# A transformer block on one core: batch period of 70 slots in place of 88, normalisations on ScalarE, row shifts in two bfloat16 parts

## The chip, the cores and the metric

The kernel runs on one core of a Trainium2 chip. The metric is the device time of the program in microseconds. Three runs of the kernel before gave 1015.95, 1017.95 and 1021.41 us, so the median is 1017.95 us.

## What is computed

The input is eight batches of 512 tokens with 128 features, in float32. A small product gives each batch six modulation vectors (`sa, ca, ga, sb, cb, gb`). Then, per batch:

```python
h = layernorm(x) * (1 + ca) + sa
q, k, v = rope(silu(h @ Wq)), rope(silu(h @ Wk)), h @ Wv       # 16 heads of 8
out = (tril(q @ k.T) @ v) * sigmoid(h @ Wg1 @ Wg2)             # linear attention, causal
x = x + ga * (layernorm(out) * ln_w + ln_b) @ Wo
h = layernorm(x) * (1 + cb) + sb
h = h + softmax(q2 @ k2.T / sqrt(8)) @ v2 @ w_proj             # q2, k2, v2 from layernorm(h)
z = layernorm(h) * ln2_w + ln2_b
e = argmax(z @ gate_w + gate_b)                                # one of eight experts per token
x = x + gb * (h + gelu(z @ w1[e]) @ w2[e])
```

## The kernel before, in words

The program is written by hand for each engine. A batch ("row" in the code) goes through five parts: `inputs` (first layer norm, the product for q, k and v, the rotation, transposes of q and k), `linear` (linear attention by four chunks of 128 tokens, its layer norm, `Wo`, the sum x1, its layer norm, the modulation h and its layer norm), `keys` (softmax queries and keys), the softmax itself, and `finish` (projection, layer norm, choice of expert, the scatter of the rows to DRAM by expert). After the eighth batch a loop over 40 tiles of 128 sorted tokens does the expert layers. It is not touched.

**The softmax** works on 64 tiles of 128 x 512 scores per batch, numbered `a` or `m`: four groups `g` of four heads, by four token tiles. Each tile is computed twice on TensorE. In the first pass (`max_scores`, L1081) VectorE takes each query's row maximum (L1495). In the second (`shifted_scores`, L1108) the score comes out transposed and already less that maximum, as the maximum sits in extra rows of the operand; ScalarE takes the exponential (L821) and `weighted_values` (L1124) multiplies it by the values. So that bfloat16 products are exact enough, q and k are split into three bfloat16 parts (`parts`, 0 to 2), which SyncE's queue stores to DRAM (seven stores, L486) and reads back in the packed layout, group by group (L507, L511). The maximum of a group is also split into three parts on VectorE (`split_maxima`, L1477 to L1483), transposed on TensorE (`shift_rows`, L1095), copied by ScalarE (L813), and put into its rows of `q_pairs` by four DMAs of SyncE's queue (L526), which the second pass waits for at m = 0, 16, 32 and 48.

**What sets the order.** `softmax_row` on TensorE, ScalarE and VectorE walks through slots `s`. In slot s the tile a = s is in its first pass, tile m = s - LAG_S2 in its second, and the values follow LAG_PV slots later. The other parts of neighbouring batches are generators ("stages") that issue their next piece when the slot number reaches the constants at the top of the file. Each engine works its own list in that order, and a piece waits for a semaphore where it depends on another engine. In the loop a call does the softmax of batch i, `finish(i-1)`, `linear(i+1)`, `keys(i+1)` and `inputs(i+2)`. It covers slots 12 to 99, which is 88 slots per batch: the next batch's first 12 maxima lie in slots 88 to 99, and none in slots 64 to 87; exponentials lie in slots 24 to 87. Banks 0 and 1 of PSUM hold the first pass's tiles in turn, banks 2 and 3 the second pass's, so that tile a waits for the taking of tile a - 2.

```python
LAG_S2 = 16 + 8;  LAG_PV = 12;  SHIFT = 18
CHUNK_AT, UNIT_AT, ATTEND_AT = (85, 93, 14, 22), (0, 3), (94, 15, 23, 31)
LN_X_AT, T_X_AT, QKV_AT, GATE_AT, ROPE_AT, T_QK_AT = 58, 65, (67, 68, 69, 70), 72, 74, 80
```

**Layer norm** is spread over two engines: VectorE takes the statistics (`variances`, L1259 to L1273), GpSimd the power -0.5 (`rsqrt`, L599), and VectorE normalises four tiles of 128 x 128 (`normalize`, L1280). There are five per batch (x, linear attention, x1, h, and the one in `finish`). **The rotation**: VectorE multiplies by cos (L1343), GpSimd by sin (`cross`, L646), VectorE adds (L1350). **Splitting**: ScalarE rounds part 0 (L772), VectorE takes the rest (L1393), GpSimd makes part 1 (L618) and part 2 (L621). **Carrying**: ScalarE copies h and x1 aside for `finish` (`carry`, L796, L798). **SyncE's queue** in a softmax row sends shift 0 and 1, the load for `finish` and of the next x, shift 2, the next modulation, shift 3, and then `pack` (stores and group loads) of the next batch. **GpSimd** also makes the blocks of q (`query_blocks`, L607) for the units of linear attention (TensorE L902, VectorE L1302), modulates h (L630, L634) and scatters (L666).

Of the kernel before, what the change touches and what calls it, by code (L numbers as in the profile page):

```python
# [34 lines left out]
DVE_STEPS = 80  # L35
# [13 lines left out]
P_AT, PROJ_AT, LN2_AT, T2_AT, LOGITS_AT, ROUTE_AT, COUNT_AT = 14, 16, 18, 25, 27, 28, 32  # L49
VALUES_AT = 19  # L50
CARRY_AT = 33
LN_SLOTS = 4

CHUNK_AT, UNIT_AT, ATTEND_AT = (85, 93, 14, 22), (0, 3), (94, 15, 23, 31)
LN_ATTN_AT, T_ATTN_AT, OUT_AT, X1_AT, LN_X1_AT, LN_H_AT, T_H_AT = 34, 40, 42, 43, 45, 53, 59

KEY_AT = (61, 62)

LN_X_AT, T_X_AT, QKV_AT, GATE_AT, ROPE_AT, T_QK_AT = 58, 65, (67, 68, 69, 70), 72, 74, 80
# [25 lines left out]
PARTS = 3  # L85
SLICES = 8
# [17 lines left out]
for _name, _n in (("ident", P), ("causal", P), ("blockdiag", P), ("half_mask", HEADS // 2), ("cos", 4 * HD),  # L104
                  ("sin", 4 * HD), ("first_three", 1), ("rank", E), ("ones", P),
# [7 lines left out]
def constants(tokens):  # L113
# [20 lines left out]
    put("first_three", p % HD < PARTS)  # L134
# [11 lines left out]
def build(nc, a, out, scratch, slots):  # L146
# [8 lines left out]
    with ExitStack() as ctx:  # L155
# [30 lines left out]
        stats = sb("stats", [P, NT, 6])  # L186
        moments = sb("moments", [P, 3, NT])
        vareps = sb("vareps", [P, NT])
        rstd = sb("rstd", [P, NT])
# [8 lines left out]
        x1_gated = after_silu[:, 1].rearrange("p (t n) -> p t n", n=P)  # L198
        x1_kept = sb("x1_kept", [P, NT, P])
# [3 lines left out]
        pT = sb("pT", [P, S])  # L203
        rot = sb("rot", [P, NT, 2 * P])
# [28 lines left out]
        shift = sb("shift", [P, HG, NT, HJ, PARTS], BF16)  # L233
        shift_rest = sb("shift_rest", [P, NT, HJ])
        shiftT = sb("shiftT", [PARTS * HJ, 2, S], BF16)
# [66 lines left out]
        var_ready = sem("var_ready")  # L302
        rstd_ready = sem("rstd_ready")
# [11 lines left out]
        silu_ready = sem("silu_ready")  # L315
        rot_ready = sem("rot_ready")
# [13 lines left out]
        carried = sem("carried")  # L330
# [5 lines left out]
        rest_ready = sem("rest_ready")  # L336
        parts_ready = sem("parts_ready")
# [74 lines left out]
        def input_bank(row):  # L412

            return 2 if is_row(row, 0) or is_row(row, 1) else 0
# [9 lines left out]
        def _(sp):  # L424
# [54 lines left out]
            def pack(row, core):  # L479

                if core is None:
                    sp.wait_ge(aux_stored, 48)
# [18 lines left out]
                if core is None:  # L501
                    sp.wait_ge(zero_rows, 16)
# [11 lines left out]
            def softmax_row(i, has_before, has_inputs, has_next):  # L514
                for g in range(HG):
# [3 lines left out]
                    if g == 2 and has_inputs:  # L519
                        next_x(i + 2)  # L520
# [1100 lines left out]
```

## Time and profile before

| | us |
|---|---|
| median of three runs | 1017.95 |
| the profiled execution | 1016.16 |
| its span | 1013.9 |
| PE busy | 814.0 |
| DVE busy | 686.4 |
| ACT busy | 452.0 |
| POOL busy | 285.6 |

The profile's engines are PE (TensorE matmuls), PEld (its weight loads), DVE (VectorE), ACT (ScalarE), POOL (GpSimd) and SP (SyncE). A line such as L1495 is that line of the kernel. A group of instructions is given with its count, its busy time in us and the mean ns of one, then the idle time before them and what ended it. Ends of matmuls are modelled, so a PE that is busy isn't a PE at its peak. A granted clock of 1.00 is 2.4 GHz.

### The profile page before, as it was taken

How to read it: one execution, taken by the hardware profiler on the slowest of the kernel's cores; microseconds unless marked ns; L12 is line 12 of the kernel's file. 1: busy time of each engine (PE TensorE's matmuls, PEld its weight loads, DVE VectorE, ACT ScalarE, POOL GpSimd, SP SyncE). 2: the span in 40 equal slices, each digit the busy share in tenths (PEclk: the TensorE clock that was granted, in tenths of full speed). 3: DMA queues.
4: the chain of work that ended last, by engine and by line, in shares of the span. 5: the costliest groups of instructions: out<-in, count | busy, mean ns of one | idle time of the engine just before them, and what ended most of it. 6: DMA issues, size and time to landing. Idle time of an engine off the chain costs nothing.

```text
span 1013.9 us, 18985 instructions
## 1 busy us (share of the span) xinstructions
PE 814.0 (80%) x6050; PEld 378.2 (37%) x6051; DVE 686.4 (68%) x1812; ACT 452.0 (45%) x866; POOL 285.6 (28%) x285
## 2 busy tenths in 40 slices
PE   4625688897889788978998899889988878935996
PEld 1312242343234323332334233423342232225996
DVE  3444887289848984898579857985798388342443
ACT  2002026814581458145814572457235727704663
POOL 2322202412341134113421332133213111022564
PEclk9767899999999999999999999999999999967998
DMA  4104000310131013101310231023101311065441
GB/s 127 59 18 138 8 2 20 114 34 3 62 112 35 1 60 114 31 1 60 104 41 1 60 100 45 1 60 94 52 1 43 96 52 43 2 213 140 128 127 58
DMA packets 60557, 62.38 MB, mean 62 GB/s; under 512 B 8243, under 2 KB 56136, under 8 KB 60512
## 3 DMA queue, kind: packets, MB, share of 16 engines
q1 hardware_dynamic: 56608, 52.60, 17.6%
q0 software_dynamic: 3328, 8.41, 2.3%
q10 hardware_dynamic: 576, 0.79, 0.3%
q8 instruction: 26, 0.43, 0.2%
q14 instruction: 19, 0.16, 0.1%
HBM read 35.96 MB, written 23.84 MB: 59 GB/s over the span
## 4 chain that ended last, share of the span: by engine, by line
PE 32%; DVE 30%; issue 23%; POOL 8%; ACT 5%; DMA 1%; DVEq 1%; POOLq 0%; SPq 0%; ACTq 0%
DVE negmax L1495 13%; PE bank L902 5%; PE bank L1124 5%; PE bank L1108 4%; PE bank L1081 4%; POOL out L715 4%; PE bank L925 3%; DVE norm L1280 3%; DVE scores_m L1302 3%; DVE stats L1259 3%; PE bank L884 2%; ACT exps L821 2%; PE bank L954 1%; PE bank L930 1%; PE bank L1024 1%
## 5 line engine op out<-in xcount | busy, mean ns | idle before, releaser
L821 ACT ACTIVATE exps<-bank 128x512 f32<-128x512 f32 x512 | 295.8, 597 | 222.9 <-PE bank L1108 219.9
L1495 DVE TENSOR_REDUCE negmax<-bank 128x1 f32<-128x512 f32 x512 | 335.7, 683 | 32.0 <-PE bank L1081 30.9
L1081 PE MATMUL bank<-k_packed,q_pairs 128*128 128x512 bf16 x512 | 198.5, 396 | 76.3 <-DVE negmax L1495 68.2
L1108 PE MATMUL bank<-q_pairs,k_packed 128*128 128x512 bf16 x512 | 188.9, 383 | 5.5 <-ACT exps L821 3.8
L599 POOL TENSOR_TENSOR rstd<-vareps,minus_half 128x4 f32<-128x4 f32 x40 | 40.7, 1019 | 488.1 <-DVE vareps L1273 488.1
L1124 PE MATMUL bank<-exps,vones 128*32 128x256 f32 x2048 | 162.5, 390 | 15.0 <-ACT yT L826 15.0
L1081 PEld LDWEIGHTS bank<-k_packed,q_pairs 128*128 128x128 bf16 x512 | 48.0, 97 | 240.4 <-DVE negmax L1495 196.8
L1302 DVE TENSOR_TENSOR scores_m<-bank,table 128x1024 f32<-128x1024 f32 x64 | 78.1, 1222 | 20.4 <-PE bank L902 19.8
L1124 PEld LDWEIGHTS bank<-exps,vones 128*32 128x32 f32 x2048 | 41.5, 108 | 112.2 <-issue 59.0
L1108 PEld LDWEIGHTS bank<-q_pairs,k_packed 128*128 128x128 bf16 x512 | 50.5, 100 | 77.0 <-ACT exps L821 40.4
L902 PE MATMUL bank<-q_blocks,kT 64*128 64x512 f32 x256 | 74.6, 667 | 4.1 <-POOL q_blocks L607 2.0
L607 POOL TENSOR_TENSOR q_blocks<-qT,table 128x1024 f32<-128x1024 f32 x32 | 59.7, 1896 | 39.4 <-ACT qT L754 39.4
L1401 DVE RECIPROCAL recip<-bank 128x16 f32<-128x16 f32 x32 | 8.1, 252 | 75.0 <-PE bank L1024 75.0
L826 ACT ACTIVATE yT<-bank 128x512 f32<-128x512 f32 x32 | 19.2, 600 | 75.9 <-PE bank L1124 75.9
L813 ACT ACTIVATE shiftT<-bank 12x512 bf16<-12x512 f32 x32 | 18.6, 582 | 76.6 <-PE bank L1095 76.5
L715 POOL DMA_INDIRECT out<-x,q_blocks x40 | 41.1, 1027 | 20.7 <-POOL pauses L594 18.4
L1188 PE MATMUL bank<-exps,yT 128*128 x320 | 43.6, 279 | 1.3 <-ACT yT L854 1.2
L1178 PE MATMUL bank<-vones,silu_qk 128*128 128x128 f32 x320 | 44.4, 283 | 0.0
L1337 DVE SCALAR_TENSOR_TENSOR silu_qk<-tanh_qk,bank 128x256 f32<-128x256 f32 x32 | 13.4, 419 | 44.6 <-ACT v_heads L747 44.6
L1178 PEld LDWEIGHTS bank<-vones,silu_qk 128*128 128x128 f32 x320 | 40.4, 198 | 0.7 <-issue 0.3
L925 PE MATMUL bank<-scores_m,v_heads 128*32 128x128 f32 x1024 | 40.4, 307 | 0.0
L1563 DVE COPY silu_qk<-exps 128x512 f32 x40 | 17.2, 429 | 33.6 <-PE bank L1178 30.1
(168 smaller groups left out, 1038.9 us busy)
## 6 DMA issues: line engine op xcount, KB each, us to landing
k_packed<-packed_rows SPq DMA_DIRECT2D x32, 256.0 KB, 2.8
q_pairs<-packed_rows SPq DMA_DIRECT2D x128, 64.0 KB, 2.4
q_blocks<-slots SPq DMA_DIRECT2D x40, 192.5 KB, 2.5
packed_rows<-parts SPq DMA_DIRECT2D x24, 256.0 KB, 2.9
packed_rows<-parts SPq DMA_DIRECT2D x8, 384.0 KB, 2.6
packed_rows<-parts SPq DMA_DIRECT2D x24, 128.0 KB, 2.8
x<-in_x SPq DMA_DIRECT2D x8, 256.0 KB, 8.2
rows<-modulation SPq DMA_DIRECT2D x8, 256.0 KB, 8.1
```

Of the source, the lines that this page charges most:

```text
L607: nc.gpsimd.tensor_tensor(q_blocks[:, c], qT[:, c * P:(c + 1) * P].unsqueeze(1) .broadcast_to([P, HEADS // 2, P]), const("half_mask").unsq ...
L715: pool.indirect_dma_start(out_rows, bass.IndirectOffsetOnAxis(ap=z_in[:, r, TOKEN].bitcast(U32), axis=0), y_tile[:, r % 4, :], None, bound ...
L821: nc.scalar.activation(exps[:, w % EXP_RING, j, :], bank[:, 2 + m % 2, :], ACT.Exp, scale=SCALE)\
L902: last = mm(bank[:, b + half, :].rearrange("p (h n) -> p h n", n=P), tile(kT[on, :], c), q_blocks[on, c, HJ * n:HJ * (n + 1), :], start=Tr ...
L925: last = mm(bank[QR * q:QR * (q + 1), 5, 0:P], v_heads[:, c, q, QR * n:QR * (n + 1)], scores_m[:, c % 2, q, n, :], start=c == 0 and n == 0 ...
L1081: mm(bank[:, a % 2, :], tile(q_pairs[:, g, j], t), k_part(g, j), start=True, stop=True)\
L1108: mm(bank[:, 2 + m % 2, :], tile(k_part(g, j), t), q_pairs[:, g, j], start=True, stop=True).then_inc(s2_mm, 1)
L1124: last = mm(bank[QR * j:QR * (j + 1), 4, on], vones[:, t, HJ * g + j, :], exps[:, w % EXP_RING, j, on], start=t == half == 0, stop=t == NT ...
L1178: last = mm(tile(bank[:, 2 + r % 2, :], t), tile(w1_tile[:, r % 2], t), zT[:, r % 2, :], start=True, stop=True)
L1188: last = mm(bank[:, 6 + r % 2, 0:P], tile(geluT[:, r % 2], t), w2[:, bass.ds(e, 1), t, :].rearrange("p a n -> p (a n)"), start=t == 0, sto ...
L1302: V.tensor_tensor(scores_m[:, c % 2].rearrange("p (a b) j n -> p b a j n", b=2)[:, n], bank[:, b:b + 2, :].rearrange("p a (j n) -> p a j n ...
L1495: V.tensor_reduce(negmax[:, g, j, t:t + 1], bank[:, a % 2, :], AX, ALU.max, negate=True)\
```

## The change

The period becomes 70 slots: a call covers slots 29 to 98, the next batch's first 29 maxima lie in slots 70 to 98 and its first four exponentials in slots 95 to 98, so that six slots (64 to 69) are without a maximum. `inputs` and linear attention up to x1 are one stage in slots 45 to 98; `branch` holds the layer norms of x1 and h and the former `keys`, in slots 29 to 51. All normalising goes to ScalarE, as `x * rstd - mean * rstd`, for which GpSimd makes one more product. The rotation's sum goes to GpSimd. The maximum is split into two parts, not three. Part 1 of q and k is made by ScalarE. h and x1 are carried by four DMAs of SyncE's queue. That queue gets a new order. Each batch computes the same, but for the third part of the shift.

```diff
-LAG_S2 = 16 + 8
-LAG_PV = 12
-SHIFT = 18
-Y_AT = LAG_S2 + LAG_PV + 17
-HEAD = 12
-FIRST_HEAD = 28
+LAG_S2 = 25
+LAG_PV = 10
+SHIFT = 19
+Y_AT = (55, 69, 98)
+PERIOD = 70
+HEAD = 64 + LAG_S2 + LAG_PV - PERIOD
+FIRST_HEAD = 32
+P_AT, PROJ_AT, LN2_AT, T2_AT, LOGITS_AT, ROUTE_AT, COUNT_AT = 31, 34, 14, 39, 41, 41, 48
+VALUES_AT = 30
+LN_X1_AT, LN_H_AT, T_H_AT, KEY_AT = 29, 37, 44, (47, 48)
+LN_X_AT, T_X_AT, QKV_AT, GATE_AT, ROPE_AT, TURN_AT, T_QK_AT = 45, 50, (52, 54, 54, 56), 25, 50, 84, 67
+UNITS_AT, ATTENDS_AT = (71, 73, 75, 77, 79, 81, 82, 85), (78, 82, 83, 87)
+LN_ATTN_AT, T_ATTN_AT, OUT_AT, X1_AT = 89, 96, 98, 111
+NORM_X_AT, NORM_ATTN_AT, NORM_X1_AT, NORM_H_AT, NORM2_AT = 48, 94, 33, 42, 37
...
             def softmax_row(i, has_before, has_inputs, has_next):
...
+                send_shift(i, 1)
+                if has_next:
+                    sp.wait_ge(h_ready, i + 2)
+                if has_inputs:
+                    load_mod_cols(i + 2)
+                if has_next:
+                    sp.wait_ge(max_mm, i * NQ + 49)
+                if has_inputs:
+                    load_mod(i + 2)
+                if has_next:
+                    store_parts(i + 1)
+                if has_before:
+                    sp.wait_ge(kept, i)
+                sp.dma_start(h_kept[:, :, :], h_aside[:, :, :]).then_inc(kept_landed, 16)
+                sp.dma_start(x1_kept[:, :, :], x1_aside[:, :, :]).then_inc(kept_landed, 16)
+                if has_next:
+                    sp.wait_ge(parts_stored, (i + 1) * 16 * STORES + 16 * STORES)
+                    load_group(0)
+                send_shift(i, 2)
+                if has_next:
+                    sp.wait_ge(kept_landed, 32 * i + 32)
+                    put_aside()
+                    sp.wait_ge(s2_mm, i * NQ + 32)
+                    load_group(1)
+                if has_before:
+                    sp.wait_ge(scattered, 16 * NT * i)
+                    load_gb(i)
+                send_shift(i, 3)
+                if has_next:
+                    sp.wait_ge(s2_mm, i * NQ + 48)
+                    load_group(2)
+                    sp.wait_ge(s2_mm, i * NQ + 64)
+                    load_group(3)
+                    send_shift(i + 1, 0)
...
+                nc.gpsimd.tensor_tensor(rstd[:, k], vareps[:, k], minus_half[:, :], ALU.pow).then_inc(root_ready, 1)
+                roots[1] += 1
+                pool.wait_ge(root_ready, roots[0] + roots[1])
+                nc.gpsimd.tensor_tensor(offset[:, k], moments[:, k, 0, :], rstd[:, k], ALU.mult).then_inc(done, 1)
+
+            def rotate(row):
+                pool.wait_ge(turned, row + 1)
+                pool.wait_ge(crossed, 2 * row + 2)
+                nc.gpsimd.tensor_tensor(rot[:, :, :], rot[:, :, :], tanh_qk[:, :, :], ALU.add).then_inc(rot_ready, 1)
...
-                    nc.gpsimd.tensor_tensor(parts[:, part, 1, :], rest[:, part, :],
-                                            const("ones")[:, 0:1].broadcast_to([P, S]), ALU.mult)                        .then_inc(parts_ready, 1)
...
             def softmax_row(before, after, ahead):
...
                     rsqrt(var_ready, rstd_ready, after * LNS + LN_X1 + 1)
                     modulate(after)
+                if before is not None:
+                    rsqrt(var2_ready, rstd2_ready, before + 1, 1)
+                    finish(before)
+                if after is not None:
                     rsqrt(var_ready, rstd_ready, after * LNS + LN_H + 1)
                 if ahead is not None:
                     rsqrt(var_ready, rstd_ready, ahead * LNS + LN_X + 1)
                 if after is not None:
                     split(after)
+                if before is not None:
+                    scatter(before)
                 if ahead is not None:
                     cross(ahead)
+                    rotate(ahead)
                     for c in range(NT):
                         query_blocks(ahead, c)
+                    rsqrt(var_ready, rstd_ready, ahead * LNS + LN_ATTN + 1)
...
+            def normalize(src, k, ready, count, signal, dst=norm):
+                act.wait_ge(ready, count)
+                for t in range(NT):
+                    last = nc.scalar.activation(dst[:, t, 0:P], src[:, t, :], ACT.Identity, scale=rstd[:, k, t:t + 1],
+                                                bias=offset[:, k, t:t + 1])
+                last.then_inc(signal, 1)
...
+                for part in range(2):
+                    yield KEY_AT[part] + 3
+                    act.wait_ge(rest_ready, row * 2 + part + 1)
+                    nc.scalar.activation(parts[:, part, 1, :], rest[:, part, :], ACT.Identity)\
+                        .then_inc(second_ready, 1)
...
-            def carry(row, has_before):
...
-                step(V.tensor_tensor(shift_rest[:, :, :], exact, shift[:, g, :, :, 0], ALU.subtract))
-                settle()
-                step(V.tensor_copy(shift[:, g, :, :, 1], shift_rest[:, :, :]))
-                settle()
-                V.tensor_tensor(shift[:, g, :, :, 2], shift_rest[:, :, :], shift[:, g, :, :, 1], ALU.subtract)\
+                V.tensor_tensor(shift[:, g, :, :, 1], exact, shift[:, g, :, :, 0], ALU.subtract)\
                     .then_inc(shift_ready, 1)
```

The values' product and the router's results move from bank 4 to bank 5 and some waits on TensorE go with them: the first values of a batch (slot 35) wait for the projection of the batch before to be taken, the transposes of `finish` for the second shift's copy. The former banks 2 and 3 or 0 and 1 of `inputs` are now always 6 and 7.

## Rows read from the trace of the kernel before

**Rows 1.** The page: busy time of the engines, and the chain that ended last

```profile
PE 814.0 (80%) x6050; PEld 378.2 (37%) x6051; DVE 686.4 (68%) x1812; ACT 452.0 (45%) x866; POOL 285.6 (28%) x285
...
PE 32%; DVE 30%; issue 23%; POOL 8%; ACT 5%; DMA 1%; DVEq 1%; POOLq 0%; SPq 0%; ACTq 0%
```

**Rows 2.** Busy time by stretch, us, first maximum to first maximum

```profile
95.00:205.60 110.60, 90.75 (x606) 35.20 (x607) 77.33 (x177) 48.56 (x97) 28.40 (x20) 0.93 0.15 46
...
409.30:511.70 102.40, 88.72 (x672) 35.79 (x672) 79.47 (x207) 49.77 (x98) 29.06 (x25) 0.98 0.16 51
...
716.60:812.40 95.80, 82.15 (x648) 32.93 (x652) 71.54 (x185) 45.10 (x82) 18.23 (x18) 0.98 0.14 45
812.40:886.40 74.00, 62.96 (x455) 22.85 (x459) 50.26 (x120) 41.93 (x77) 8.04 (x10) 0.98 0.10 31
886.40:1013.90 127.50, 91.36 (x761) 86.42 (x760) 51.32 (x169) 54.22 (x93) 56.07 (x88) 0.84 0.46 132
```

**Rows 3.** The same view, one period by slots: 88-99, 12-23, 24-63, 64-87

```profile
409.30:422.10 12.80, 11.88 (x109) 4.14 (x110) 11.53 (x18) 0.98 (x2) 0.74 (x1) 1.00 0.14 41
422.10:440.50 18.40, 15.72 (x127) 8.51 (x126) 16.36 (x45) 1.81 (x4) 3.37 (x3) 0.91 0.00 1
440.50:486.50 46.00, 39.09 (x281) 14.75 (x279) 41.90 (x130) 27.54 (x50) 10.75 (x11) 1.00 0.11 33
486.50:511.70 25.20, 22.03 (x161) 8.39 (x160) 9.68 (x18) 19.44 (x44) 14.20 (x10) 1.00 0.40 125
```

**Rows 4.** Windows of L821 alone: the last batch, with maxima and then without

```profile
832.30:868.10 35.80, 21.77 (x39) 0.97 0.10 31
868.10:886.40 18.30, 13.36 (x24) 1.00 0.01 2
```

**Rows 5.** Groups of one period (409.3 to 511.7 us), DVE

```profile
L1495 DVE TENSOR_REDUCE negmax<-bank 128x1 f32<-128x512 f32 x64 | 42.2, 683 | 2.3 <-PE bank L1081 2.2
...
L1280 DVE TENSOR_SCALAR norm<-x,moments,rstd 128x128 f32<-128x128 f32 x8 | 2.4, 339 | 0.0
...
L1280 DVE TENSOR_SCALAR norm<-bank,moments,rstd 128x128 f32<-128x128 f32 x4 | 1.4, 403 | 0.0
...
L1350 DVE TENSOR_TENSOR rot<-rot,tanh_qk 128x1024 f32<-128x1024 f32 x1 | 1.2, 1225 | 1.9 <-POOL tanh_qk L646 1.9
```

**Rows 6.** Groups of the whole span that the moved operations resemble

```profile
L599 POOL TENSOR_TENSOR rstd<-vareps,minus_half 128x4 f32<-128x4 f32 x40 | 40.7, 1019 | 488.1 <-DVE vareps L1273 488.1
...
L666 POOL DMA_INDIRECT slots<-rows,slot x32 | 31.6, 988 | 11.4 <-issue 11.4
...
L849 ACT ACTIVATE vones<-bank,ln_cols 128x128 f32<-128x128 f32 x40 | 18.3, 457 | 35.0 <-PE bank L1166 35.0
L1481 DVE CAST shift<-shift_rest 128x16 bf16<-128x16 f32 x32 | 10.0, 313 | 1.1
L594 POOL TENSOR_TENSOR pauses<-minus_half 128x1 f32<-128x1 f32 x48 | 9.0, 188 | 45.7 <-DVE x L1577 24.2 <-issue 20.5
```

**Rows 7.** The timeline in order of time: GpSimd and DVE beside each other

```profile
487.25 0.61 DVE L1477 CAST shift<-negmax 128x16 bf16<-128x16 f32 x1
487.90 1.19 POOL L621 TENSOR_TENSOR parts<-rest,parts 128x512 bf16<-128x512 f32 x1
488.11 1.01 DVE L1481 CAST shift<-shift_rest 128x16 bf16<-128x16 f32 x1
```

**Rows 8.** The timeline, SyncE's queue in the same period

```profile
490.43 2.77 SPq L526 DMA_DIRECT2D q_pairs<-shiftT  x4
493.35 3.99 SPq L486 DMA_DIRECT2D packed_rows<-parts  x7
499.58 0.36 SPq L507 DMA_DIRECT2D k_packed<-packed_rows  x1
499.98 2.43 SPq L511 DMA_DIRECT2D q_pairs<-packed_rows  x4
```

**Rows 9.** The page's DMA issues: KB each, median us to landing

```profile
q_pairs<-packed_rows SPq DMA_DIRECT2D x128, 64.0 KB, 2.4
```

More of the change, by code:

```diff
@@ L85 @@
 PARTS = 3
+SHIFT_PARTS = 2
 SLICES = 8
@@ L410, in max_tile, with both @@
             return None, None
-        def input_bank(row):
-            return 2 if is_row(row, 0) or is_row(row, 1) else 0
+        def both(i, following, s):
+            return [(row, at) for row, at in ((i, s), (following, s - PERIOD)) if row is not None]
         def unit_bank(row, u):
@@ L541, in _ @@
             next_mod(1)
-            pack(0, None)
+            put_aside()
+            sp.wait_ge(aux_stored, 48)
+            store_parts(0)
+            sp.wait_ge(parts_stored, 16 * STORES)
+            sp.wait_ge(zero_rows, 16)
+            for g in range(HG):
+                load_group(g)
+            send_shift(0, 0)
             softmax_row(0, False, True, True)
@@ L669, in softmax_row @@
             def softmax_row(before, after, ahead):
-                if before is not None:
-                    rsqrt(var2_ready, rstd2_ready, before + 1)
-                if before is not None:
-                    finish(before)
-                if after is not None:
-                    rsqrt(var_ready, rstd_ready, after * LNS + LN_ATTN + 1)
-                if before is not None:
-                    scatter(before)
                 if after is not None:
@@ new lines, in softmax_row @@
+                    for row, at in both(i, following, s):
+                        m = at - LAG_S2
+                        if 0 <= m < NQ:
+                            w, j = divmod(m, HJ)
+                            act.wait_ge(s2_mm, row * NQ + m + 1)
+                            if j == 0 and (w >= EXP_RING or not is_row(row, 0)):
+                                act.wait_ge(pv_mm, row * HG * NT + w + 1 - EXP_RING)
+                            nc.scalar.activation(exps[:, w % EXP_RING, j, :], bank[:, 2 + m % 2, :], ACT.Exp,
+                                                 scale=SCALE).then_inc(exp_ready, 1)
+                        if m >= LAG_PV + 15 and (m - LAG_PV) % 16 == 15:
+                            g = (m - LAG_PV) // 16
+                            act.wait_ge(pv_mm, row * HG * NT + NT * (g + 1))
+                            nc.scalar.activation(yT[:, g, :], bank[:, 4, :], ACT.Identity).then_inc(yT_ready, 1)
@@ L978, in inputs @@
                         unit(row, c, n)
-            def linear(row, core):
-                for c in range(1, NT):
-                    if c >= 2:
-                        yield from chunk(row, c)
-                    yield ATTEND_AT[c]
-                    attend(row, c, core)
                 yield LN_ATTN_AT - 1
@@ L1305, in take_unit @@
                     .then_inc(unit_taken, 1)
-            def chunk(row, c):
-                for n in range(2):
-                    yield CHUNK_AT[c] + UNIT_AT[n] + 1
-                    take_unit(row, c, n)
             def gate(row, c):
```

431 lines of the change are left out of this document (195 added, 236 removed).

## The prediction

> **What bounds the kernel now.** The page comes first [rows 1]: TensorE is busy 80% of the span and VectorE 68%, and the chain that ended last is split between them, 32% and 30%, with 23% of issue. So no engine is full over the span. The reader should see two engines that hand tiles to each other. The busy time by stretch, cut where a batch's first maximum runs, tells how the span is made [rows 2]: 95 us before the first maximum, then seven periods (110.6, five that sum to 511.0 from 205.6 to 716.6, and 95.8), the last batch with 74.0, and 127.5 for the end. A period in the loop takes 102.4 us, with VectorE busy for 79.5, ScalarE for 49.8 and GpSimd for 29.1.
>
> Cut by slots, that period shows where it loses [rows 3]. In slots 88 to 99 VectorE is busy 90%, in 12 to 23 89%, in 24 to 63 91%: wherever there are maxima, it is nearly full. In slots 64 to 87 there are none, and it is busy 9.7 of 25.2 us, while ScalarE does exponentials. The change spreads the maxima over 64 of 70 slots and takes work off VectorE.
>
> **What a slot costs.** Its base first. A maximum takes 0.66 us (42.2 over 64) [rows 5]. The last batch has little other work: 40 slots with both a maximum and an exponential took 35.8 us, or 0.895 each, of which I put 0.87 down to the slot and the rest to `finish`; 24 slots with exponentials alone took 18.3 us, or 0.76 [rows 4]. In the loop the bases are 12 x 0.66 = 7.9 us, again 7.9, 40 x 0.87 = 34.8, and 24 x 0.76 = 18.3. The stretches took 12.8, 18.4, 46.0 and 25.2 [rows 3], so all other work cost 4.9 + 10.5 + 11.2 + 6.9 = 33.5 us. VectorE's own share of it is 79.5 - 42.2 = 37.3 us busy; the rest is TensorE's, whose units, transposes and products stand in the same order between the tiles.
>
> **The change, part by part.**
>
> *Seventy slots.* 58 of them will have a maximum and an exponential (29 to 63, 70 to 88, 95 to 98), six an exponential alone, six a maximum alone: 58 x 0.87 + 6 x 0.76 + 6 x 0.66 = 59.0 us.
>
> *VectorE.* It loses the normalising: 2.4 us for two layer norms, 1.4 for the one from PSUM, and 1.2 for each of the two that have the form of half of the first row, in all 6.2. It loses the rotation's sum, 1.2 [rows 5]. The split loses two small operations per group: the copy takes 0.31 us as a mean [rows 6] and the difference some 0.2, so 8 x 0.26 = 2.1. Left are 79.5 - 9.5 = 70.0 us, of which 27.8 are not maxima.
>
> *What the other work then costs.* The low bound lets all 33.5 us follow VectorE: 33.5 x 27.8 / 37.3 = 25.0, a period of 84.0. The high bound leaves them, as TensorE has the same other work as before: 92.5. VectorE was the nearly full engine in three of the four stretches, so I take two thirds of the way down: 33.5 - 5.7 = 27.8, and 86.8 us.
>
> *ScalarE* gets 20 normalisations. The nearest row is its copy of 128 x 128 with scale and offset, 0.457 us [rows 6], so 9.1 us; two roundings of part 1 and the two lost copies of h and x1, all 128 x 512, cancel. From 49.8 us it goes to about 59, of 87: covered, as the second pass has two banks and ScalarE may be late by a slot and a half. Where that cover is thin is slots 48 to 57: roundings, a normalisation and the tanh work stand between ten exponentials. I put nothing on it beyond the bounds.
>
> *GpSimd* gets five products of 128 x 4. The nearest row is 0.19 us for one column, the upper bound the power's 1.02 [rows 6]; I take 0.2, the same kind of operation. It gets the rotation's sum, twice a 128 x 512 operation that takes 1.19 [rows 7], so between 2.1 and 2.4, and loses two operations of part 1 of the same size. About 30 us of 87: covered. A layer norm's chain becomes longer: 1.8 us on ScalarE for 1.2 to 1.4 on VectorE, and 0.3 on GpSimd, about 0.9. The slots leave 3 to 5 between statistics and normalising, which covers it in the loop but not before the first maximum.
>
> GpSimd and VectorE do get in each other's way: two copies of 16 columns took 0.61 and 1.01 us, and the second ended with GpSimd's operation beside it [rows 7]. The Trainium skill, "SBUF — State Buffer", section "SBUF: two separate sides", says that the two share a port pair under an exclusive lock, held for a whole instruction, against a VectorE operation with two SBUF inputs or in a two-port mode. That speaks against moving the rotation's sum, which by that rule could hold VectorE for up to 2.1 us a period, 15 us in seven, and make the forecast 942. The trace agrees on the mechanism, by the two copies. The sum stays without it: GpSimd loses two operations of part 1 that could hold VectorE as long.
>
> *The copies of h and x1* become four DMAs of 256 KB. Nothing waits for them within ten slots, except through the queue's order.
>
> *SyncE's queue* is the new risk. Shift 2 is ready at slot 51 and is wanted at slot 57. It now stands behind the stores of the next batch's parts, their landing, and the load of group 0. ScalarE rounds the last part 1 in slot 51 and GpSimd needs 1.2 us after it, so the last part is there some 2.7 us into slot 51. Then a store of about 0.5 us, 2.24 us until the load (497.34 to 499.58), loads of 0.36 and 2.43, the shift's four issues of 2.77 [rows 8], and a landing that no row shows; the loads of the same queue land 2.4 us after issue [rows 9], so I take 2 for this smaller one. That is 13 us after slot 51 begins, and six slots at 1.25 to 1.5 us give 7.5 to 9: TensorE would stand for 4 us. As all engines go in order, what stands behind it is everything; but ScalarE and VectorE are behind at that point and catch up, so I count 2 us. The ends are 0 and 6. Shift 3 (67 for 73) and shift 0 of the next batch (89 for 95) have about as long as a shift had before.
>
> **The sum.** The period is 86.8 + 2 = 88.8 us, 13.6 less. The first maximum comes later: three layer norms at 0.9 and a rotation 0.9 slower, less about 1 as part 1 and 2 overlap, with something for waits: 95 + 4. The seven periods are 110.6 + 511.0 + 95.8 - 7 x 13.6 = 622.2 us. The last batch has 89 slots for 88: 75. The end has a layer norm by ScalarE: 127.5 + 1.5. With a period as before these terms would make 99 + 717.4 + 75 + 129 = 1020.4 us, from which the rivals are worked out. The span is 99 + 622.2 + 75 + 129 = 925.2 us; the profiled execution is 2.3 us more than its span, so 927.5 against its 1016.2. That execution is 1.8 us under the median of the runs shown.
>
> **The rivals.** *VectorE alone sets it.* The period is 84.0 and shift 2 is in time. For it speaks its 90% in three stretches; against it that TensorE is busy 85 to 93% of the same stretches. 18.4 us less seven times: 1020.4 - 128.8 + 2.3 = 894 us. The floor is VectorE at 90%, 77.8 us, and 850.
>
> *TensorE's other work keeps its price.* The period is 92.5 and the stall is full, 96.5: 1020.4 - 41.3 + 2.3 = 981 us. For it speaks that TensorE's work is the same and packed into 70 slots, and the 23% of issue in the chain.
>
> *The queue sets it, and the kernel is slower.* SyncE's queue sends shift 2 after the group's load, shift 3 after the wait for the scatter, and shift 0 of the next batch after group 3. If each lands 5.5 us late, the period is 86.8 + 16.5 = 103.3, and the time 1020.4 + 6.3 + 2.3 = 1029 us. It decides from about 15 us of stall per period. For it speaks the sum on shift 2 above; against it, that GpSimd's scatter begins at slot 55 and takes 4 x 1.0 us [rows 6] and a landing, some 8 us, while shift 3 is due 12 slots on.
>
> *It doesn't do what it says.* The slots are shorter in number, but each waits as long as is won: 1016 us.
>
> **How the numbers follow.** The forecast has 0.45, VectorE alone 0.25, TensorE's price 0.20, the queue 0.06 and no change 0.04. The likeliest one's own range is 905 to 955. The whole range goes from between the first rival's price and its floor to just past the third case's 981: 868 to 985 leaves out the two last cases and the floor, together under 0.2. A measurement of this kernel can tell about 0.5% from no change, here 5 us. Faster by more is 0.90, within it 0.03, slower 0.07.
>
> **What would show it.** In the changed profile: maxima of successive batches 89 us apart; VectorE busy 70 us in that period, about 79%; 160 normalisations by ScalarE at about 0.46 us; in the timeline the shifts' DMAs of group 2 right behind five loads, and TensorE idle at the thirty-third tile of the second pass with the DMA from `shiftT` named. A period under 80 us would prove the base of 0.87 per slot wrong; one over 97 us would mean a wait that I didn't see.

## The result and the profile after

The kernel after took 978.9 us (974.7 to 986.0 over four runs) beside 1018.6 for the kernel before: a ratio of 0.962 (95% interval 0.955 to 0.969). The forecast was 927.5. The time lies in the range, but the gain is under half of what I forecast, and the nearest number is the third rival's 981 us, in which TensorE's other work keeps its price. The profiled execution took 982.6 us, its span 980.8.

The page of the kernel after: busy time, and the chain that ended last.

```profile
PE 781.1 (80%) x5958; PEld 381.9 (39%) x6051; DVE 641.9 (65%) x1580; ACT 511.9 (52%) x1026; POOL 297.3 (30%) x317
...
issue 32%; PE 28%; POOL 15%; ACT 8%; DVE 7%; SPq 4%; DMA 4%; POOLq 1%; ACTq 0%; another core or an unknown queue 0%; DVEq 0%
```

VectorE's 30% of the chain became 7%, and GpSimd, SyncE's queue and DMA have 23% between them. The same cuts as [rows 2], first maximum to first maximum: the head, the first period, three in the loop, the last period, the last batch and the end.

```profile
0.00:95.90 95.90, 47.68 (x242) 23.22 (x244) 33.17 (x108) 22.95 (x58) 30.07 (x33) 0.77 0.27 84
95.90:188.10 92.20, 73.16 (x504) 30.87 (x513) 66.15 (x146) 43.20 (x92) 28.27 (x23) 0.93 0.20 61
...
285.80:382.10 96.30, 81.68 (x659) 35.73 (x670) 74.70 (x178) 56.98 (x118) 30.34 (x29) 1.00 0.21 66
382.10:478.00 95.90, 81.72 (x660) 35.73 (x670) 74.70 (x178) 57.03 (x118) 30.37 (x29) 1.00 0.21 65
...
575.70:674.40 98.70, 85.50 (x659) 37.09 (x670) 74.18 (x178) 57.20 (x118) 30.29 (x29) 0.95 0.20 63
674.40:773.20 98.80, 82.57 (x637) 34.09 (x648) 70.30 (x162) 51.25 (x98) 22.11 (x23) 0.91 0.19 59
773.20:852.80 79.60, 68.50 (x536) 25.61 (x548) 48.41 (x108) 52.90 (x99) 8.27 (x11) 0.98 0.11 34
852.80:980.80 128.00, 91.75 (x756) 86.89 (x750) 50.68 (x167) 55.85 (x96) 56.71 (x89) 0.85 0.46 132
```

The seven periods sum to 677.3 us where I had 622.2: 55.1 of the 55.6 us that the span misses. The last batch is 4.6 over (79.6 for 75), the head 3.1 and the end 1.0 under. ScalarE is busy 57.0 for my 59, GpSimd 30.4 for 30, but VectorE 74.7 for 70.0. The five loop periods aren't alike: two took 96.3 and 95.9 us at a granted clock of 1.00, the other three 97.6 to 98.7 at 0.95 to 0.97. Their mean of 97.3 us is over the 97 that the prediction named as the sign of a wait it didn't see.

**The shifts are late.** TensorE's second pass on the page, then SyncE's queue around shift 2 of the period from 382.1 us (start, duration, instruction), and TensorE's two stops in that period, for shift 0 and for shift 2:

```profile
L1167 PE MATMUL bank<-q_pairs,k_packed 128*128 128x512 bf16 x473 | 185.6, 397 | 33.2 <-DMA q_pairs<-shiftT 28.4
```

```profile
456.34 1.57 SPq L492 DMA_DIRECT2D packed_rows<-parts  x3
457.95 0.52 SPq L547 DMA_DIRECT2D h_kept<-h_aside  x1
458.51 0.59 SPq L548 DMA_DIRECT2D x_kept<-x_aside  x1
459.51 0.38 SPq L512 DMA_DIRECT2D k_packed<-packed_rows  x1
459.93 2.44 SPq L516 DMA_DIRECT2D q_pairs<-packed_rows  x4
462.48 2.52 SPq L523 DMA_DIRECT2D q_pairs<-shiftT  x4
```

```profile
418.73 0.39 PE L1167 MATMUL bank<-q_pairs,k_packed 128*128 128x512 bf16 x1 [1.44 <-DMA q_pairs<-shiftT]
466.72 0.39 PE L1167 MATMUL bank<-q_pairs,k_packed 128*128 128x512 bf16 x1 [1.65 <-DMA q_pairs<-shiftT]
```

ScalarE copied shift 2 at 456.9; it went out at 462.5, behind the last stores, two copies and five loads. TensorE stood 1.7 us for it, and 1.4 for shift 0. In the loop's periods the two stops come to 3.1 to 3.5 us, in the whole span to 28.4, of which 5.7 are one stop in the last period.

**VectorE lost less than was taken off it.** Normalising, the rotation's sum and two operations per group are gone, but some of the moments' operations of 128 x 4 take longer. VectorE's groups of the period, the timeline of VectorE and GpSimd at two of them, and a place in a later period:

```profile
L1328 DVE TENSOR_TENSOR moments<-stats 128x4 f32<-128x4 f32 x5 | 1.8, 362 | 0.0
L1326 DVE TENSOR_TENSOR moments<-stats 128x4 f32<-128x4 f32 x5 | 1.8, 356 | 0.0
L1331 DVE TENSOR_TENSOR moments<-moments 128x4 f32<-128x4 f32 x5 | 1.8, 355 | 0.0
```

```profile
438.02 0.16 DVE L1326 TENSOR_TENSOR moments<-stats 128x4 f32<-128x4 f32 x1
438.09 0.16 DVE L1327 TENSOR_TENSOR moments<-stats 128x4 f32<-128x4 f32 x1
438.12 1.21 POOL L707 TENSOR_TENSOR rows<-h_kept,rows 128x512 f32<-128x512 f32 x1 [1.91 <-ACT rows L798]
438.17 1.18 DVE L1328 TENSOR_TENSOR moments<-stats 128x4 f32<-128x4 f32 x1
439.38 0.17 DVE L1330 TENSOR_SCALAR moments<-moments 128x4 f32<-128x4 f32 x1
439.40 1.19 POOL L710 TENSOR_TENSOR rows<-rows,x_kept 128x512 f32<-128x512 f32 x1
439.46 1.15 DVE L1331 TENSOR_TENSOR moments<-moments 128x4 f32<-128x4 f32 x1
```

```profile
635.65 1.18 POOL L710 TENSOR_TENSOR rows<-rows,x_kept 128x512 f32<-128x512 f32 x1
635.78 1.08 DVE L1330 TENSOR_SCALAR moments<-moments 128x4 f32<-128x4 f32 x1
```

One in five of each group takes about 1.17 us instead of 0.16, and ends within 0.03 us of GpSimd's operation beside it. VectorE's operation with one input and a number (L1330) isn't exempt: in this period it took 0.17 us, as it began 0.02 us ahead of GpSimd's, and in the later one it began 0.13 us behind it and took 1.08. In the same view of the kernel before each of the three groups had 0.8 us: 3 us more per period, as layer norms now stand in slots where GpSimd modulates h (beside L1326) and finishes the batch before (beside the other two). The other 1.7 us that VectorE is over my 70.0 were not followed to a line.

### The profile page after: what moved, and what is told of

Same layout as the page of the kernel before. It is cut to its first block, busy times and chain, and to the rows that moved or that the text cites. A ratio compares the mean times of both kernels' runs of the same rounds, so it can differ in the third digit from the quotient of the medians.

```text
span 980.8 us, 18992 instructions
## 1 busy us (share of the span) xinstructions
PE 781.1 (80%) x5958; PEld 381.9 (39%) x6051; DVE 641.9 (65%) x1580; ACT 511.9 (52%) x1026; POOL 297.3 (30%) x317
## 4 chain that ended last, share of the span: by engine, by line
issue 32%; PE 28%; POOL 15%; ACT 8%; DVE 7%; SPq 4%; DMA 4%; POOLq 1%; ACTq 0%; another core or an unknown queue 0%; DVEq 0%
PE bank L1183 6%; PE bank L1167 5%; PE bank L1137 4%; POOL out L774 4%; PE bank L977 4%; POOL rstd L646 3%; POOL q_blocks L663 3%; ACT norm L798 2%; DMA q_pairs<-shiftT 2%; PE bank L961 2%; ACT exps L898 2%; DVE negmax L1518 2%; SPq L516 2%; SPq L523 2%; PE bank L998 2%
## 5 line engine op out<-in xcount | busy, mean ns | idle before, releaser
L1137 PE MATMUL bank<-k_packed,q_pairs 128*128 128x512 bf16 x459 | 180.4, 399 | 43.7 <-DVE negmax L1518 41.5
L1167 PE MATMUL bank<-q_pairs,k_packed 128*128 128x512 bf16 x473 | 185.6, 397 | 33.2 <-DMA q_pairs<-shiftT 28.4
L1183 PE MATMUL bank<-exps,vones 128*32 128x256 f32 x2048 | 169.3, 404 | 11.9 <-ACT yT L903 8.7
L1137 PEld LDWEIGHTS bank<-k_packed,q_pairs 128*128 128x128 bf16 x512 | 50.0, 98 | 196.0 <-DVE negmax L1518 109.5
L961 PE MATMUL bank<-table,norm 128*128 128x128 f32 x96 | 18.9, 330 | 36.1 <-ACT norm L798 25.6
L1249 PEld LDWEIGHTS bank<-exps,yT 128*128 128x128 f32 x320 | 39.7, 195 | 2.2 <-issue 2.0
L798 ACT ACTIVATE norm<-x,offset,rstd 128x128 f32<-128x128 f32 x64 | 26.3, 482 | 24.2 <-POOL offset L649 24.2
L926 ACT ACTIVATE vones<-bank,ln_cols 128x128 f32<-128x128 f32 x40 | 18.3, 457 | 35.7 <-PE bank L1227 35.6
```

The source lines that it names most:

```text
L1137: mm(bank[:, a % 2, :], tile(q_pairs[:, g, j], t), k_part(g, j), start=True, stop=True)\
L1167: mm(bank[:, 2 + m % 2, :], tile(k_part(g, j), t), q_pairs[:, g, j], start=True, stop=True).then_inc(s2_mm, 1)
L1183: last = mm(bank[QR * j:QR * (j + 1), 4, on], vones[:, t, HJ * g + j, :], exps[:, w % EXP_RING, j, on], start=t == part == 0, stop=t == NT ...
L1249: last = mm(bank[:, 6 + r % 2, 0:P], tile(geluT[:, r % 2], t), w2[:, bass.ds(e, 1), t, :].rearrange("p a n -> p (a n)"), start=t == 0, sto ...
```

## The experiments

Periods are first maximum to first maximum, from each run's trace.

**1 and 2. Shift 2 early, then also shift 0.** SyncE sends shift 2 ahead of the last stores, the copies and the loads; in the second run also shift 0 of the next batch ahead of group 3's load.

```
-            def store_parts(row):
+            def store_parts(row, between=None):
...
+                if between is not None:
+                    send_shift(*between)
...
-                    store_parts(i + 1)
+                    store_parts(i + 1, (i, 2))
...
+                    send_shift(i + 1, 0)
...
-                    send_shift(i + 1, 0)
```

> One part of the queue's order undone: SyncE sends shift 2 as soon as both parts 1 are stored, ahead of the last two stores, the copies of h and x1 and the load of group 0. In the changed kernel ScalarE had shift 2 ready at 456.9 + 0.6 us and the queue sent it at 462.5. Theory S (the late shift stops everything behind it): TensorE's idle time on the DMA from shiftT falls from 28.4 us to about 12, the periods shorten by 2 to 3 us (by more in the one before the last batch) and the time falls by 15 to 22 us, to about 960. Rival F (the other engines use the stop to catch up): the idle time goes, the periods stay within 1 us, and the time falls by less than 6 us.

> As the run before, and shift 0 of the next batch is sent ahead of the load of group 3 (it was ready at 413.4 us and sent at 415.2). Theory S: TensorE's idle time on the DMA from shiftT falls under 5 us in all, and the time falls by another 8 to 12 us. Rival F: no more than 3 us.

969.9 us (0.953; 0.951 to 0.955), then 956.7 (0.941; 0.938 to 0.943). TensorE's idle time on `shiftT` over the span fell from 28.4 to 19.2 and 7.6, and the loop's periods from 97.3 (mean of five) to 95.4 and 93.8. These late shifts cost the change 22 us. Shift 0 is the one that the prediction had given "about as long as a shift had before". Which of the two cost more isn't settled: the medians give 9 and 13 us, but the four runs of the kernel after lie 11 us apart; the loop's periods give 1.9 and 1.6, but the first version's ran at a granted clock of 1.00 throughout (95.2 to 95.4 us), and against the 95.9 and 96.3 us that the kernel after took at that clock, shift 2 gave 0.5 to 0.9. What follows is measured on this second version, whose loop is steady to 0.1 us. Its period:

```profile
376.50:470.33 93.83, 82.89 (x659) 35.98 (x670) 74.00 (x179) 57.06 (x118) 30.39 (x29) 0.98 0.22 67
```

With the shifts in time the period is still 7.0 us over the 86.8 of the forecast. 93.8 less the base of 59.0 leaves 34.8 for all other work, which was 33.5 before.

**3. VectorE normalises in the new schedule.**

```
-                    last = nc.scalar.activation(dst[:, t, 0:P], src[:, t, :], ACT.Identity, scale=rstd[:, k, t:t + 1],
-                                                bias=offset[:, k, t:t + 1])
+                    last = V.tensor_scalar(dst[:, t, 0:P], src[:, t, :], rstd[:, k, t:t + 1], offset[:, k, t:t + 1],
+                                           ALU.mult, ALU.add)
```

> One part undone in the new schedule: VectorE normalises again (20 operations of 0.34 to 0.40 us per batch, 6.2 us busy), in the slots in which ScalarE did; GpSimd's product stays. Theory T (the work of TensorE between the tiles keeps its price, so VectorE's saving bought little): the period grows by less than 2 us and the time by less than 14 us, or even falls as ScalarE and the layer norms' chains get shorter. Rival V (VectorE's time passes on in full where it is nearly full): the period grows by 5 to 6 us and the time by 35 to 45 us.

993.8 us (0.976; 0.974 to 0.978), 15 over the kernel after. But the run is mixed with something else. VectorE's waits name no engine for 9.6 us, and the timeline puts them at the loop's start:

```profile
DVE stats L1298 <- issue: 9.6, 4, 2.5
```

```profile
328.24 0.69 DVE L1398 TENSOR_TENSOR x<-silu_qk,x 128x512 f32<-128x512 f32 x1
331.45 0.49 DVE L1298 BATCH_NORM_STATS2 stats<-x 128x6 f32<-128x128 f32 x2 [2.52 <-issue]
```

```profile
q14 instruction: 40, 0.32, 0.1%
```

The kernel after has 20 such instruction packets; here there are twice as many, and the four stops stand at starts of the loop, about every 100 us. Without the 9.6 us, some 5 us would be left (an estimate, 14.9 less 9.6). But VectorE's busy time rose by only 2.5 us per period (74.7 to 77.2), not by the 6.2 of the normalising: the three groups of the moments' operations, in other places now, fell from 5.4 to 2.9 us. So the run can't tell the third rival from the others.

**4. VectorE does the rotation's sum.**

```
-                nc.gpsimd.tensor_tensor(rot[:, :, :], rot[:, :, :], tanh_qk[:, :, :], ALU.add).then_inc(rot_ready, 1)
+                yield 64
...
+                V.tensor_tensor(rot[:, :, :], rot[:, :, :], tanh_qk[:, :, :], ALU.add).then_inc(rot_ready, 1)
```

> One part undone: VectorE adds the rotation's two products (1.2 us) in slot 64, and GpSimd does not (2.4 us). Theory T: within 4 us of the changed kernel. Rival V: 5 to 9 us slower, 1.2 us for each of seven periods. Rival L (GpSimd's operation held VectorE up): 5 to 15 us faster.

975.0 us (0.958; 0.956 to 0.960), where the kernel after had 978.9 with runs from 974.7 to 986.0: the two can't be told apart. The first period falls from 92.2 to 88.0, probably as the chain of the second batch's inputs is shorter there; the loop's have a mean of 96.9 for 97.3.

**5, 12. TensorE's work added and taken away**, on the version with both shifts early: every other product of the second pass is done twice, then half of the values' product is left out.

```
+                if m % 2 == 0:
+                    mm(bank[:, 2 + m % 2, :], tile(k_part(g, j), t), q_pairs[:, g, j], start=True, stop=True)
```

```
+                if part and t:
+                    return
```

> On the version with both shifts early (periods of 93.8 us): TensorE issues every other second-pass product twice, 32 more of about 0.23 us, 7.2 us more per period. Theory T (TensorE's work between the tiles sets the period): the period grows by 5 us or more and the time by 35 us or more. Rival V (VectorE sets it, TensorE has the gaps that its idle records show): it grows by less than 2 us, the time by less than 15.

> Both shifts early, and the second half of the values' product left out for three of four token tiles: TensorE is spared 12 groups of 0.45 us, 5.4 us per period. Theory H (either engine's time passes on by about half): the period falls from 93.8 by 2 to 4 us. Theory T in full: by 4.5 us or more. Rival V: by less than 1 us.

The second leaves out the values' product of three of four key tiles for the second half of the queries. Measured: 981.5 us (0.965; 0.957 to 0.972) and 942.7 (0.926; 0.924 to 0.929). The period of the first:

```profile
384.53:481.99 97.46, 90.20 (x703) 37.75 (x702) 74.87 (x179) 57.14 (x117) 30.36 (x29) 1.00 0.21 64
```

The period rises by 3.6 us. How much work was added isn't read from 82.9 and 90.2: the trace of the version with both shifts early lacks some matmuls (659 records in its period, where experiment 7's has 671). In the kernel before, whose trace has them, the same edit adds 6.6 us (experiment 15), and by that some 55% passes on (an estimate, 3.6 of 6.6). Experiment 12's trace lacks about as many, so its difference stands: taken away are 5.5 us (82.9 to 77.4, mean of five periods), and 2.0 of them come back as a shorter period (91.8): 36%.

**6, 13, 8. VectorE's work added, added without an instruction, and taken away**, on the same version: a copy of 128 columns ahead of every other maximum; maxima that read two overlapping windows of 320 columns; maxima over 256 columns.

```
+                        if a % 2 == 0:
+                            V.tensor_copy(extra[:, 0:P], bank[:, a % 2, 0:P])
```

```
-                        V.tensor_reduce(negmax[:, g, j, t:t + 1], bank[:, a % 2, :], AX, ALU.max, negate=True)\
+                        both = bass.AP(src.tensor, src.offset, [list(src.ap[0]), [192, 2], [1, 320]])
+                        V.tensor_reduce(negmax[:, g, j, t:t + 1], both, mybir.AxisListType.XY, ALU.max, negate=True)\
```

```
+                        V.tensor_reduce(negmax[:, g, j, t:t + 1], bank[:, a % 2, 0:2 * P], AX, ALU.max, negate=True)\
```

> The same version, with a copy of 128 columns (some 0.28 us) on VectorE ahead of every other maximum, about 9 us more per period. Theory T: the period grows by less than 3 us. Rival V: by 7 us or more, the time by 50 us or more. If both engines hand work back and forth with neither full (theory H), this and the run on TensorE each pass on half to four fifths of what they add.

> On the kernel with both shifts early (956.74 us, period 93.8). Every maximum reads 640 columns instead of 512 (two windows of 320 that overlap), with no instruction more in the loop: about 0.13 us each, 8.5 us of VectorE per period, which raises it from 74.0 to 82.5 busy. Theory A, TensorE's list in order and its handoffs set the pace and VectorE's time passes on for a fifth (the half maxima passed on 22%): 1.9 us per period, some 972 us, up to 985 where VectorE is nearly full and pays whole. Theory B, VectorE passes on two thirds as the prediction had it: 5.7 us per period, 1002 us. If VectorE's reload of code at each start of the loop was the stretched copies' main cost, it isn't here, and the stops at the start of the loop are gone.

> The same version with the maxima taken over 256 of the 512 columns, so that the shift is that of half a row: VectorE is spared about 64 x 0.27 = 17 us per period. Theory T: the period falls by less than 4 us. Rival V: by 12 us or more. Theory H: by 6 to 12 us.

The last leaves out the second half of each row: its shift is the maximum of the first half. Measured: 978.7 us (0.962; 0.955 to 0.969), 980.1 (0.965; 0.961 to 0.970) and 932.7 (0.917; 0.910 to 0.923). The copies are mixed with the same stops as experiment 3:

```profile
DVE stats L1324 <- issue: 9.5, 4, 2.6
```

```profile
q14 instruction: 41, 0.34, 0.1%
```

The wider maxima aren't; they have 20 packets. A period of each of the two clean runs, the wider maxima first:

```profile
579.80:676.30 96.50, 84.73 (x671) 35.60 (x670) 81.70 (x178) 57.19 (x118) 30.37 (x29) 1.00 0.20 65
```

```profile
366.28:456.76 90.48, 83.71 (x671) 35.59 (x670) 59.03 (x178) 56.80 (x118) 30.29 (x29) 1.00 0.22 69
```

Upwards the five loop periods rise by 3.1 us (93.8 to a mean of 96.9) for 7.7: 40%. Downwards they fall by 3.3 for 15.0: 22%. Relieving VectorE gives little in this version.

**7. ScalarE's work added**: an exponential of 128 columns ahead of every other one.

```
+                            if m % 2 == 0:
+                                nc.scalar.activation(extra[:, 0:P], bank[:, 2 + m % 2, 0:P], ACT.Exp, scale=SCALE)
```

> The same version, with an exponential of 128 columns into a spare tile (some 0.3 us) on ScalarE ahead of every other exponential, about 9 us more per period. Theories T, V and H, which take ScalarE as covered: less than 2 us per period. Rival A (ScalarE, which got the normalising, sets the stretch of slots 48 to 57): 3 us or more.

961.4 us (0.945; 0.938 to 0.952). A period:

```profile
374.85:469.30 94.45, 84.62 (x671) 35.67 (x670) 74.71 (x179) 62.11 (x150) 30.36 (x29) 1.00 0.23 66
```

That is 0.7 us per period for 5 us more of ScalarE. Normalising on ScalarE is covered, as the prediction had it.

**9 and 10. Shift 3 ahead of the load of gamma and beta, then also VectorE's rotation sum.** In the version with both shifts early, TensorE had one stop of 5.5 us left, in the last batch. SyncE's queue there, and the trace's rows on two loads (KB each, us to landing):

```profile
743.55 0.59 SPq L457 DMA_DIRECT2D rows<-modulation  x1
744.18 2.52 SPq L525 DMA_DIRECT2D q_pairs<-shiftT  x4
```

```profile
k_packed<-packed_rows SPq DMA_DIRECT2D x32, 256.0 KB, 2.9
...
rows<-modulation SPq DMA_DIRECT2D x8, 256.0 KB, 8.1
```

```
-                    load_gb(i)
                 send_shift(i, 3)
...
+                    load_gb(i)
```

> Both shifts early, and the load for the end of the batch before (eight us to landing, ahead of shift 3 in the same queue, and behind the wait for the scatter) moved behind shift 3. In the period before the last, TensorE stood 5.5 us at the tile that waits for shift 3. Theory Q (the small shift lands only when the slow load ahead of it in the queue has landed): that stop goes, the last batch from its first maximum to its last exponential falls from 83.6 to about 78 us, the periods in the loop stay at 93.8, and the time is about 951 us. Rival: the stop is the queue's issue time alone, and less than 2 us are won.

> As the run before, with the rotation's sum by VectorE in slot 64. Undone alone in the changed kernel it gave 975.0 us against some 979. Theory L (GpSimd's 2.4 us operation and its place in GpSimd's queue cost as much as VectorE's 1.2 us): 0 to 4 us faster than the run before. Rival V: 5 us or more slower.

949.5 us (0.933; 0.931 to 0.934) and 946.7 (0.931; 0.929 to 0.932). The last batch takes 75.8 us instead of 83.6, against my 75. With this stop the late shifts come to 29 us (978.9 to 949.5). With the rotation's sum on VectorE the first period is 6.1 us shorter (94.2 to 88.1), while the loop's periods are 0.4 longer (93.8 to 94.2): in the loop the move to GpSimd did gain, a third of the sum's 1.2 us. Experiment 10's is the fastest version here that computes the whole reference: 3.3% under the kernel after, 7.0% under the one before.

**11. The kernel before, with ScalarE normalising** in its 88 slots.

```
-                    last = V.tensor_scalar(dst[:, t, 0:P], src[:, t, :], moments[:, 0, t:t + 1], rstd[:, t:t + 1],
-                                           ALU.subtract, ALU.mult)
+                    last = nc.scalar.activation(dst[:, t, 0:P], src[:, t, :], ACT.Identity, scale=rstd[:, k, t:t + 1],
+                                                bias=offset[:, k, t:t + 1])
```

> The kernel before, in its 88 slots, with one part of the change alone: ScalarE does all normalising, GpSimd makes the product of mean and root; slots as in the kernel before. VectorE is spared 6.2 us a period. Theory V (VectorE's time passes on where it is nearly full): the period falls from 102.4 by 4 to 6 us, the time to 975 to 988. Theory T (TensorE's other work keeps its price): by less than 2 us, the time above 1003.

1040.7 us (1.023; 1.021 to 1.025), slower than before, which I had not expected. This run, too, stops at the loop's start:

```profile
DVE negmax L1515 <- issue: 10.6, 6, 2.5
```

```profile
q14 instruction: 40, 0.33, 0.1%
```

These stops are 10.6 us of the 23 that it lies over the kernel before, so its total can't be compared. Its inner stretch can. From the first exponential to the 41st, with no such stop, it took 47.3 us where the kernel before takes 46.5:

```profile
456.84:504.15 47.31, 38.90 (x284) 15.06 (x287) 38.80 (x115) 33.30 (x67) 12.64 (x17) 1.00 0.12 33
```

```profile
440.47:486.99 46.52, 39.61 (x289) 14.92 (x287) 42.42 (x131) 28.06 (x51) 10.97 (x12) 1.00 0.11 33
```

Four of its five layer norms are normalised in that stretch. VectorE is busy 3.6 us less there, and nothing was gained. Why not, the run doesn't say: the chain over GpSimd and ScalarE is longer, and both could give back what VectorE saves.

**14 and 15. What a microsecond is worth in the kernel before**: maxima over 256 columns (again the second half of each row is left out), and every other product of the second pass done twice. The edits are those of experiments 8 and 5.

> On the kernel before. The maximum over 256 of 512 columns (so the shift is that of half a row): VectorE loses 15 us per period, from 79.5 to 64.5 of 102.4, with no instruction more or less. Theory A, about a fifth passes on here too: 3.3 us per period, 26 in all, some 991 us. Theory B, VectorE sets the three stretches with maxima as the prediction read them: the 40 tiles with maxima and the 24 beside them lose their 0.24 us each for two thirds at least, 10 us per period, some 937 us.

> On the kernel before. 32 of 64 products of the second pass are done twice, 7.2 us of TensorE per period. Theory A, TensorE's list passes on about half, as on the kernel with both shifts early (51%): 3.7 us per period, 29 in all, some 1046 us. Theory B, VectorE was the nearly full engine and TensorE had room: under 1.5 us per period, below 1030 us.

947.0 us (0.930; 0.929 to 0.932) and 1034.9 (1.016; 1.012 to 1.019). A period of each:

```profile
384.10:476.80 92.70, 85.64 (x672) 35.39 (x674) 63.54 (x208) 49.11 (x98) 29.09 (x25) 1.00 0.19 56
```

```profile
417.50:522.20 104.70, 95.25 (x704) 38.41 (x706) 79.37 (x208) 50.03 (x98) 29.10 (x25) 0.98 0.17 50
```

By the means of five periods, before the change 9.5 of 15.9 us of maxima passed on (102.2 to 92.7), 60%, and of TensorE's time 2.3 of 6.6 (102.2 to 104.5), 35%. Part of the 9.5 goes with the clock: at a granted clock of 1.00 the kernel before took 101.3 us in the one period that it has there, and the light maxima ran at 1.00 throughout; that pair gives 54%. After the change, with the shifts in time, the same two edits gave 22% and some 55% (experiments 8 and 5), the wider maxima 40% and TensorE's lighter list 36%. So VectorE's time lost much of its price and TensorE's gained some, in the course of the change; neither engine alone sets the period after it. TensorE's matmuls of the first pass show it as idle time: one period of before, of before with half maxima, of the version with early shifts, and of that with half maxima.

```profile
L1081 PE MATMUL bank<-k_packed,q_pairs 128*128 128x512 bf16 x64 | 24.7, 393 | 8.5 <-DVE negmax L1495 8.2
```

```profile
L1081 PE MATMUL bank<-k_packed,q_pairs 128*128 128x512 bf16 x64 | 23.9, 385 | 1.8 <-DVE negmax L1495 1.5
```

```profile
L1140 PE MATMUL bank<-k_packed,q_pairs 128*128 128x512 bf16 x58 | 22.7, 396 | 6.6 <-DVE negmax L1521 6.3 <-issue 0.2
```

```profile
L1140 PE MATMUL bank<-k_packed,q_pairs 128*128 128x512 bf16 x64 | 24.3, 385 | 3.0 <-DVE negmax L1521 2.8
```

With light maxima the 88 slots take 92.7 us and the 70 slots 90.5. TensorE is busy for 85.6 and 83.7 of that, so it is mostly its own list that is left, and packing it into fewer slots moved it by 2.2 us.

## Why the prediction was wrong

**The step that failed** is the one on what the other work then costs: "I take two thirds of the way down: 33.5 - 5.7 = 27.8, and 86.8 us". Measured with the shifts in time, the other work is 34.8 and the period 93.8, so the high bound of 92.5 was the better value, and even it was 1.3 short. That is 39.5 of the 55.6 us missing: the seven periods of that version sum to 647.7, and the forecast's without shift stalls to 608.2.

Three things were wrong in it. First, VectorE was spared 4.8 us and not 9.5. At my price of 5.7 for 9.5 that alone gives 2.9 us, and a period of 89.6; the other 4.2 us rest on the price. Second, the price was held constant while the bound moved: for light maxima it was 54 to 60% before and 22% after. The period of before [rows 2] already had TensorE busy 88.7 us; the forecast of 86.8 lay under that. Some of TensorE's busy time goes with the waiting and the clock (it fell to 84.6 in experiment 7's period), but a period that is to fall by 15.6 us where TensorE idles 13.7 has to be argued from TensorE's rows, and I took my floor from VectorE alone. Third, the price of one operation may not be that of another. What the change removed was mostly normalising, and in the kernel before that gave nothing in the slots with exponentials (experiment 11, its inner stretch). As the chain of the layer norms grew there too, this third point is argued and not shown.

**The slots.** The base of 0.87 can't be told apart from the other work by these runs; only their sum was measured.

**The late shifts.** The place and mechanism of shift 2 were right, and the 2 us that I counted for it fit the 1.9 by which the loop's mean fell; that is partly luck. The stop was not 4 us but mostly 1.7 to 2.1, and at a granted clock of 1.00 sending the shift early gave only 0.5 to 0.9; the rest of the 1.9 goes with the three loop periods of the kernel after that ran at a lower clock. They hold six stretches at 1.2 GHz, and three of these begin within 1 us of the end of a stop for a shift. No run tests that link by itself. Shift 0 was passed over (a stop of 1.4 us, 1.6 per period), and so were the stop of 5.7 us in the last period and shift 3 in the last batch. The seven periods of the kernel after are 29.6 us over those of the version with both shifts early, where I had 14; 4.0 of them come back as a longer last batch (83.6 for 79.6), and the profiled execution of the kernel after is 3.7 over its median.

**VectorE's busy time** was to fall by 9.5 us and fell by 4.8. By the exclusive lock of the Trainium skill, "SBUF — State Buffer", section "SBUF: two separate sides", I had looked at the rotation's sum; the 3 us came from operations of 128 x 4 beside GpSimd's modulation and `finish`. The trace agrees with the rule for two inputs: 1.18 us for 0.16. With one input and a number it was 1.08 for 0.17; whether that operation is in a two-port mode, and the port itself, can't be seen in the trace. The sum itself takes 2.36 us on GpSimd, and moving it back gained 2.8 us in all (experiment 10): 6.1 in the first period, less what the head and the loop lost.

**What held.** ScalarE is covered: 57.0 us, and 5 more cost 0.7 a period. For the copies of h and x1 no run shows a cost but their place in the queue. Head and end are within 3.1 and 1.0 us. The last batch is 75.8 for 75 once shift 3 is in time.

**The rivals.** The third gave 981 with a period of 96.5; it was made of 92.5 and the full stall of 4, and the measured loop mean of 97.3 is made of 93.8 and 3.5, from two shifts and a lower clock in three periods. So the match of 981 with 978.9 is closer than its parts. I gave it 0.20 for the reason that the runs bear out, that TensorE's work is the same and packed closer. VectorE alone (894) fell with experiment 8: even at half maxima the kernel takes 932.7. The queue as a bound (1029) needed 15 us per period and had 3.5.

## What to carry to other kernels

Before a saving on one engine is scaled into a period, compare the new period with the busy time of every other engine in the same window, and read how long the matmuls idle for the engine that is relieved: 8.2 us of the first pass here, of a forecast 15.6. A saving's worth holds only for the operation and the version on which it was measured. When a step is moved in a DMA queue, list every transfer behind it with its due slot, those of the next batch too, and count most of the stall if all engines work in one order: stops of 3.1 to 3.5 us per period cost 3.5 as a mean here, and some 2.3 where the clock held. Before two traces are compared, compare the number of matmul records and the granted clock of the two stretches.

## What the runs showed of the hardware

Adding instructions to VectorE's loop (20 or 32 per iteration), or moving them in the kernel before, went with stops of up to 2.6 us at four starts of the loop, with the releaser "issue", and with 40 or 41 instruction packets for 19 to 21, as if its code were fetched again there. Three experiments were spoilt by it; changing the columns of an existing instruction wasn't. Experiment 11 took instructions off VectorE and had it too, so the count alone doesn't decide, and what does stays open.

VectorE's operations of 128 x 4 that began 0.05 to 0.13 us behind a GpSimd operation of 128 x 512 ended with it: 1.08 to 1.18 us for 0.16 or 0.17, with two inputs and with one.

A load of gamma and beta of 256 KB lands 8.1 us after its issue, where loads of the same size take 2.9. A shift sent behind it made TensorE stand 5.5 us; sent ahead of it, 0.9.
